# Two layers on one core: an order of its own for every batch, earlier state-space weights, three banks for the first convolution

**Trace summary.** The page is one execution under the profiler, slowest core; times in us unless marked ns, Lnnn a source line. Parts: engine busy times, 40 slices in busy tenths (PEclk is TensorE's granted clock), DMA queues, the critical chain, the costliest instruction groups (busy, mean ns, idle before and its releaser), DMA issues.

```text
span 709.9 us, 13169 instructions
## 1 busy us (share of the span) xinstructions
PE 629.7 (89%) x4344; PEld 562.9 (79%) x4344; DVE 483.9 (68%) x1074; ACT 440.6 (62%) x838; POOL 339.2 (48%) x383
## 2 busy tenths in 40 slices
PE   3677799999999999889647899999999999999993
PEld 2456698999899989878524678889988899899993
DVE  2479968676867667546435998678967788566643
ACT  3666576468646445454645785786949776776442
POOL 1276753645365535413337588355534636662201
PEclk9889999999999999999857999999999999999997
DMA  7600200110011010131300000000000000000000
GB/s 244 218 31 0 90 1 21 42 60 2 5 58 61 1 61 2 61 118 47 147 32 0 1 1 2 1 1 1 1 16 16 2 1 16 17 1 1 17 16 30
DMA packets 12738, 25.62 MB, mean 36 GB/s; under 512 B 4256, under 2 KB 9728, under 8 KB 11392
## 3 DMA queue, kind: packets, MB, share of 16 engines
q1 hardware_dynamic: 12672, 24.78, 9.8%
HBM read 22.62 MB, written 2.16 MB: 35 GB/s over the span
## 4 chain that ended last, share of the span: by engine, by line
PE 76%; DVE 10%; issue 5%; ACT 4%; POOL 2%; DMA 2%; SPq 1%; DVEq 0%; ACTq 0%; POOLq 0%
PE gla_ps L77 17%; PE gla_ps L78 15%; PE gla_ps L79 15%; PE gla_ps L2078 7%; PE gla_ps L2289 6%; PE gla_ps L2211 3%; DVE ssd_cv L1552 2%; PE gla_ps L1970 2%; DMA x_tokens<-in_x 1%; PE gla_ps L2199 1%; PE gla_ps L2222 1%; PE gla_ps L2230 1%; DVE x_lo L1294 1%; PE gla_ps L2190 1%; PE gla_ps L2191 1%
## 5 line engine op out<-in xcount | busy, mean ns | idle before, releaser
L537 POOL TENSOR_TENSOR moe_hf<-moe_hf,moe_spread 128x256 f32<-128x256 f32 x64 | 51.4, 805 | 119.1 <-DVE moe_hf L1475 88.9
L77 PE MATMUL gla_ps<-x_hi,w_moe_hi 128*128 128x256 f32 x320 | 94.3, 295 | 10.6 <-issue 9.4
L78 PE MATMUL gla_ps<-x_lo,w_moe_hi 128*128 128x256 f32 x320 | 90.4, 282 | 0.0
L79 PE MATMUL gla_ps<-x_hi,w_moe_lo 128*128 128x256 f32 x320 | 90.3, 282 | 0.0
L77 PE MATMUL gla_ps<-mlp_x_hi,w_mlp_hi 128*128 128x256 f32 x256 | 76.1, 297 | 0.5 <-issue 0.4
L77 PEld LDWEIGHTS gla_ps<-x_hi,w_moe_hi 128*128 128x128 f32 x320 | 60.8, 190 | 17.9 <-issue 15.8
L892 ACT ACTIVATE moe_hs<-gla_ps 128x256 f32<-128x256 f32 x80 | 30.7, 384 | 69.2 <-PE gla_ps L79 68.5
L1475 DVE TENSOR_TENSOR moe_hf<-gla_ps,moe_hs 128x256 f32<-128x256 f32 x80 | 33.9, 424 | 57.2 <-ACT moe_hs L892 55.9
L78 PE MATMUL gla_ps<-mlp_x_lo,w_mlp_hi 128*128 128x256 f32 x256 | 72.2, 282 | 0.0
L79 PE MATMUL gla_ps<-mlp_x_hi,w_mlp_lo 128*128 128x256 f32 x256 | 72.2, 282 | 0.0
L1552 DVE SCALAR_TENSOR_TENSOR ssd_cv<-gla_ps,conv_taps,ssd_cv 128x511 f32<-128x511 f32 (+2 forms) x72 | 53.7, 746 | 19.5 <-ACT ssd_cv L952 17.8
(11 more groups left out here) (291 smaller groups left out, 2146.9 us busy)
## 6 DMA issues: line engine op xcount, KB each, us to landing
moe_spread<-kept SPq DMA_DIRECT2D x8, 1024.0 KB, 4.7
w_moe_raw<-in_w_moe SPq DMA_DIRECT2D x4, 960.0 KB, 12.1
w_mlp_raw<-in_w_mlp SPq DMA_DIRECT2D x1, 3072.0 KB, 10.4
gla_xT<-in_xT SPq DMA_DIRECT2D x4, 512.0 KB, 4.7
x_tokens<-in_x SPq DMA_DIRECT2D x1, 2048.0 KB, 10.1
out_x<-moe_acc SPq DMA_DIRECT2D x8, 256.0 KB, 2.1
w_ssd_raw<-in_w_ssd SPq DMA_DIRECT2D x1, 1288.0 KB, 5.6
w_ssd_out_raw<-in_w_ssd_out SPq DMA_DIRECT2D x1, 512.0 KB, 6.6
```

The lines of the kernel that those rows point to most:

```text
L77: pe.matmul(out, a[0], b[0], start=start, stop=False)
L78: pe.matmul(out, a[0], b[1], start=False, stop=False)
L79: return pe.matmul(out, a[1], b[0], start=False, stop=stop)
L537: pool.tensor_tensor(hf[:, j % 2, :], hf[:, j % 2, :], spread[:, j - SHARED, :], ALU.mult).then_inc(hw_p.sem, 1)
```

**Timings so far.**

| | before |
|---|---|
| median of 3 runs | 712.98 us (711.33 to 714.88) |
| the profiled execution's own time | 712.02 us |
| its span in the trace | 709.9 us |
| TensorE matmul busy | 629.7 us (89%) |
| VectorE busy | 483.9 us (68%) |
| ScalarE busy | 440.6 us (62%) |
| GpSimd busy | 339.2 us (48%) |
| TensorE in the chain that ended last | 76% |

**Reference program.**

```python
x = hidden_states                                       # [4, 512, 256]
x = layernorm(x + gated_linear_attention(x))            # 4 heads, chunked recurrence
x = layernorm(x + experts(x))                           # 8 experts, 2 per token, and a shared one of two planes
x = layernorm(x + state_space(x))                       # below
x = layernorm(x + gated_mlp(x))                         # 1024 hidden, 8 planes of 128

def state_space(x):
    z, xBC, dt_raw = split(x @ in_proj_w.T)             # 512, 768, 8 columns
    xBC = silu(causal_conv(xBC, conv_w, taps=4) + conv_b)
    dt = softplus(dt_raw + dt_bias)
    Y = ssd_scan(heads(xBC[:512]) * dt, dt * -exp(A_log), B, C) + heads(xBC[:512]) * D
    y = Y * silu(z)
    return (y / rms(y) * norm_w) @ out_proj_w.T
```

**Change tried.**

- The common loop is gone. Each engine's steps are written out with absolute batch numbers, in an order that differs from batch to batch; the waits that protect shared PSUM banks are tables by batch and tile instead of one formula.
- The attention's memory is laid out anew: the output projection's weights get tensors of their own, so that the state-space input weights lie where the attention's projection weights, inputs and some gate tensors were. They are loaded when batch 3's projections are done, and their high part is split in two pieces, of which the convolution waits for the first alone. The output weights are still loaded after batch 3's last attention output.
- The six convolution groups of batch 0 go to banks 0, 2 and 3 in turn; the other batches keep bank 0.
- At the start, the small gate weights are loaded from ScalarE's queue, the first product waits for them alone, the tokens are loaded after the expert weights, and TensorE does 20 matmuls whose results nobody reads. The attention's value and gate weights are split ahead of the scaled output weights.

```diff
-        w_ssd, w_ssd_out = weights(ctx, "right", "w_ssd"), weights(ctx, "right", "w_ssd_out")
+        ssd_out_hi = ctx.enter_context(nc.sbuf_tensor("w_ssd_out_hi", [P, dram["w_ssd_out"].shape[1]], F32R, side="right"))
+        ssd_low = low_parts(ctx, "right", "w_ssd")
+        ssd_hi = ctx.enter_context(nc.sbuf_tensor("w_ssd_hi", [P, dram["w_ssd"].shape[1]], F32R, side="right"))
+        w_ssd, w_ssd_out = [ssd_hi] + ssd_low, [ssd_out_hi] + low_parts(ctx, "right", "w_ssd_out")
-        SSD_PIECE = dram["w_ssd"].shape[1] // 2
+        SSD_PIECES = (0, dram["conv_b"].shape[0] * DC, dram["w_ssd"].shape[1])
+        CV_FIRST = [ps[:, 0, :], ps[:, 2, :], ps[:, 3, :]]
...
+            def load_ssd():
+                sp.wait_ge(x_lo.sem, x_lo.at(BATCH - 1, 1))
+                for s, n in ((z_ps, 1), (q_ps, 1), (k_ps, 1), (v_ps, TILES)):
+                    sp.wait_ge(s.sem, s.at(BATCH - 1, n))
+                sp.dma_start(w_ssd[2][:, :], dram["w_ssd"]).then_inc(in_later, 16)
+            def load_ssd_out():
+                sp.wait_ge(x_out.sem, x_out.at(BATCH - 1, TILES))
+                sp.dma_start(w_ssd_out[2][:, :], dram["w_ssd_out"]).then_inc(in_out, 16)
...
             def later_hi(b, n):
-                act.wait_ge(in_later, 16 * 3)
+                act.wait_ge(in_later, 16 * 2)
+                if n == 0:
+                    act.wait_ge(kl_v.sem, kl_v.at(BATCH - 1, 1))
+                else:
+                    act.wait_ge(x_out.sem, x_out.at(BATCH - 1, TILES))
+                if n == 2:
+                    act.wait_ge(in_out, 16)
...
             def conv_in(b, j):
+                bank = CV if b else CV_FIRST[j % 3]
                 pe.wait_ge(ssd_x_lo.sem, ssd_x_lo.at(b, DC))
-                pe.wait_ge(later_done, 2)
+                pe.wait_ge(later_done, 1)
                 pe.wait_ge(v_v.sem, v_v.at(b, 1))
-                pe.wait_ge(cv_v.sem, cv_v.at(b, j))
+                pe.wait_ge(cv_v.sem, cv_v.at(b, j if b else max(j - 2, 0)))
                 for c in range(DC):
-                    last = split_matmul(pe, CV, wide((j * DC + c) * P, P),
+                    last = split_matmul(pe, bank, wide((j * DC + c) * P, P),
...
-            pe.wait_ge(in_const, 16 * C_PARTS)
+            def stay_awake(n):
+                for _ in range(n):
+                    pe.matmul(ps[:, 7, 0:P], ones[:, :], ones[:, :], start=True, stop=True)
+            pe.wait_ge(consts, 5)
+            stay_awake(1)
+            pe.wait_ge(in_gate, 16 * GATE_PARTS)
...
-            for p in range(FIRST, LAST):
-                conv_in(p - 5, 0)
-                ssd_projected(p - 7, 3)
-                down(p - 2, 1, 8)
-                project_gates(p + 1)
...
+            unit_weights(3, 1)
+            up(3, 1, 0)
+            down(3, 0, 8)
+            x_by_features(0, 0)
+            up(3, 1, 1)
+            down(3, 0, 9)
+            x_by_features(0, 1)
+            up(3, 1, 2)
+            step_sizes(0)
+            up(3, 1, 3)
+            step_sizes_by_tokens(0)
+            tile_gate(0, 0)
+            conv_in(0, 0)
+            up(3, 1, 4)
+            down(3, 1, 0)
+            conv_in(0, 1)
+            down(3, 1, 1)
+            down(3, 1, 2)
+            up(3, 1, 5)
+            conv_in(0, 2)
...
```

More of the change, by code:

```diff
@@ L419, in _ @@
                   .then_inc(in_moe[q], 16)
[L420 to L426, removed]
@@ L427, in _ @@
-            for n, source in (("a_log", "A_log"), ("dt_bias", "dt_bias")):
-                sp.dma_start(small[n][:, :], dram[source].rearrange("(o h) -> o h", o=1).to_broadcast([P, dram[source].shape[0]]))\
-                  .then_inc(arrived["in_small"], 16)
[L430 to L443, removed]
+                if q == 0:
+                    load_x(1)
@@ new lines, in _ @@
+            queries_lo(0, 0)
+            queries_lo(0, 1)
+            queries_lo(0, 2)
+            outputs(0, 0)
+            queries_lo(0, 3)
+            outputs(0, 1)
+            experts_lo(0, 0)
+            norm(0, 0)
+            outputs(0, 2)
+            norm(0, 1)
+            experts_lo(0, 1)
+            queries_lo(1, 0)
+            experts_lo(0, 2)
+            outputs(0, 3)
+            experts_lo(0, 3)
+            weighted(0, 0, 2)
+            weighted(0, 0, 3)
+            queries_lo(1, 1)
@@ new lines, in _ @@
+            norm(1, 1)
+            queries_lo(2, 0)
+            weighted(0, 1, 6)
+            weighted(0, 1, 7)
+            queries_lo(2, 1)
+            outputs(1, 3)
+            weighted(0, 1, 8)
+            unit_norm(0, 0)
+            weighted(0, 1, 9)
+            outputs(2, 0)
+            norm(1, 2)
+            weighted(1, 0, 2)
+            queries_lo(2, 2)
+            weighted(1, 0, 3)
+            weighted(1, 0, 4)
+            unit_norm(0, 1)
+            weighted(1, 0, 5)
+            norm(1, 3)
@@ new lines, in _ @@
+            queries_lo(3, 1)
+            weighted(1, 1, 8)
+            queries_lo(3, 2)
+            weighted(1, 1, 9)
+            outputs(2, 3)
+            norm(2, 2)
+            outputs(3, 0)
+            weighted(2, 0, 2)
+            weighted(2, 0, 3)
+            weighted(2, 0, 4)
+            norm(2, 3)
+            weighted(2, 0, 5)
+            weighted(2, 0, 6)
+            outputs(3, 1)
+            unit_norm(1, 1)
+            weighted(2, 0, 7)
+            norm(3, 0)
+            weighted(2, 0, 8)
@@ new lines, in _ @@
+            ssd_norm(0, 0)
+            values(0, 2)
+            decayed_values(0, 2)
+            rms(0, 1)
+            skipped(0, 2)
+            decayed_state(0, 2)
+            values(0, 3)
+            ssd_norm(0, 1)
+            weights_lo(0, 0)
+            skipped(0, 3)
+            ssd_spread(1, 0, 1)
+            values(1, 0)
+            ssd_spread(1, 0, 0)
+            weights_lo(0, 1)
+            rms(0, 2)
+            weights_lo(0, 2)
+            decayed_values(1, 0)
+            weights_lo(0, 3)
@@ new lines, in _ @@
+            ssd_spread(1, 3, 0)
+            decayed_state(1, 2)
+            ssd_norm(1, 0)
+            skipped(1, 3)
+            values(1, 3)
+            ssd_spread(2, 0, 0)
+            rms(1, 1)
+            ssd_spread(2, 0, 1)
+            values(2, 0)
+            decayed_values(2, 0)
+            ssd_spread(2, 1, 1)
+            skipped(2, 0)
+            rms(1, 2)
+            ssd_norm(1, 1)
+            ssd_spread(2, 1, 0)
+            mlp_unit_norm(0, 0)
+            values(2, 1)
+            rms(1, 3)
@@ new lines, in _ @@
+            ssd_norm(2, 2)
+            values(3, 1)
+            decayed_values(3, 1)
+            ssd_norm(2, 3)
+            ssd_spread(3, 3, 1)
+            rms(3, 0)
+            ssd_spread(3, 3, 0)
+            values(3, 2)
+            decayed_values(3, 2)
+            decayed_state(3, 2)
+            values(3, 3)
+            ssd_norm(3, 0)
+            skipped(3, 2)
+            skipped(3, 3)
+            rms(3, 1)
+            ssd_norm(3, 1)
+            rms(3, 2)
+            mlp_unit_norm(2, 0)
@@ new lines, in _ @@
+            split_x(0)
+            gate_abs(0)
+            gate_exp(0)
+            values_out(0, 0)
+            gate_log(0)
+            values_out(0, 1)
+            decays(0)
+            gates(0, 0)
+            values_out(0, 2)
+            keys_hi(0)
+            decayed_keys(0)
+            decayed_queries(0, 1)
+            split_x(1)
+            values_out(0, 3)
+            keys_to_tokens(0, 0)
+            decayed_queries(0, 2)
+            gates(0, 1)
+            squares(0, 0)
@@ new lines, in _ @@
+            values_out(1, 2)
+            unit_x_hi(0, 0)
+            outputs_hi(0, 2)
+            decayed_keys(1)
+            keys_hi(1)
+            logits(0, 0)
+            keys_to_tokens(1, 0)
+            unit_ratio(0, 0)
+            gate(0, 0, 0)
+            squares(0, 3)
+            split_x(2)
+            unit_weights(0, 0)
+            hidden_hi(0, 0, 0)
+            gate(0, 0, 1)
+            experts_hi(0, 3)
+            hidden_hi(0, 0, 1)
+            gate(0, 0, 2)
+            values_out(1, 3)
@@ new lines, in _ @@
+            outputs_hi(1, 0)
+            hidden_hi(0, 0, 6)
+            gate(0, 0, 7)
+            gate_exp(2)
+            unit_x_hi(0, 1)
+            gate_log(2)
+            values_out(2, 1)
+            gate(0, 0, 8)
+            squares(1, 1)
+            keys_to_tokens(1, 1)
+            hidden_hi(0, 0, 7)
+            logits(0, 1)
+            hidden_hi(0, 0, 8)
+            gate(0, 0, 9)
+            unit_ratio(0, 1)
+            decays(2)
+            gate(0, 1, 0)
+            unit_weights(0, 1)
@@ new lines, in _ @@
+            decayed_queries(2, 1)
+            gate(0, 1, 9)
+            hidden_hi(0, 1, 8)
+            squares(2, 0)
+            gates(2, 1)
+            unit_weights(1, 0)
+            hidden_hi(0, 1, 9)
+            gate(1, 0, 0)
+            unit_out(0, 0)
+            gate(1, 0, 1)
+            hidden_hi(1, 0, 0)
+            hidden_hi(1, 0, 1)
+            gate_abs(3)
```

(420 more changed lines are left out.)

2634 lines of the change are left out of this document (1767 added, 867 removed).

**Predicted.** Where the change acts, it took two stretches as not set by TensorE's work: a middle chain waiting on one bank, and a head of serial loads and attention. 713 - 30 - 15 = 668, less about 3: 665 us, range 640 to 695.

**Effect.** Run time went down by 3.7%.

| | before | after |
|---|---|---|
| median | 712.63 us (711.33 to 714.88, 4 runs) | 686.87 us (686.41 to 687.12, 4 runs) |
| the profiled execution's own time | 712.02 us | 686.41 us |
| its span | 709.9 us | 684.7 us |
| TensorE matmul busy | 629.7 us (89%) | 628.6 us (92%) |

The ratio after to before is 0.9634 (95% interval 0.9609 to 0.966), about 26 us less.

A forecast was written before the change was run, and what follows sets the result against it.

The forecast's parts named there:

- The middle: 319 to 426 us: starting batch 0's convolution chain under the last expert unit, three banks and earlier weights win about 30 of 48 us.
- The three banks as part of it: Batch 0's convolutions, 6.2 us apart on one bank: three banks let matmuls run ahead of the taps; no separate size given.
- The start: Head: first product waits 5.0 us for an unneeded load, and attention shares VectorE and ScalarE with later splits; 15 of some 56 us won.
- VectorE as the limit from 390 to 426 us: 390 to 426 us: this stretch stays bound by VectorE, 33.88 of 36 us busy.
- The dense stretches: Stretches where TensorE issues matmuls densely, such as 248 to 284 us: they gain nothing, as their work is unchanged.
- gaps between batches: Between batches: a fixed order can close gaps worth about 3 us.
- The forecast's way to a slower time: 160 expert passes each lose about 0.4 us, 64 us against 48 won: 729 us; chance of slower by over 0.5% 0.06.

**Why the prediction came out as it did.**

**The main cause of the gain.** The kernel is 26 us faster mainly because of its order: batch 0's state-space convolutions run under the last expert unit, where TensorE has other work while VectorE does the taps, and the first attention loses less. With the three banks, the early weights and the idle matmuls all undone, the new order and its loads at the start alone still take 17.5 of the 26 us (694.7 against 712.2 us). Charge each matmul its usual time from start to start (588.1 us in all, in either trace) and call the rest TensorE's loss, read at equal amounts of work done: by that the middle gives 29.2 us, the start 11.1, and about 14 are given back in the dense stretches.

**The middle, forecast 30 us:** right in size. The loss around the last expert unit and the first state-space tiles fell from 40.8 to 11.6 us. The chain was read rightly as matmul, ScalarE, taps, next matmul, 6.2 us apart: taking the bank away as its cause, alone and in the old order, made the kernel 13.2 us faster. That the size agrees is in part luck: three causes were named together without a price for each, and one of them turned out to be worth nothing in this order. Part of the gain is TensorE's clock. Before, it was granted 0.69 of it in 355 to 390 us, and an estimate from its 20.36 busy us there is that this cost 10 us at most.

**The three banks as part of it:** wrong for the kernel as changed. The forecast let order, banks and early weights add up to the middle's gain. In the new order the kernel with one bank takes 687.35 us, with three 686.87. The groups are spread under expert planes there, and the wait for a bank is filled with other work. The early weights do matter: with them loaded late the kernel took 690.18 us, 3.3 more, and ScalarE stood 3.75 us at them with expert gates behind.

**The start, forecast 15 us:** over-sized, 11.1 by the loss at equal work, and its first reason failed. That reason was that the first product waits 5.0 us for a small load it does not need. It now waits for its own loads alone, and starts later. Before and after (start, us, what, idle before it and what ended that):

```profile
5.03 1.22 PE L1896 MATMUL gla_ps<-gla_am 16*128 16x128 f32 x4 [5.03 <-DMA gla_gnorm<-in_gnorm]
13.13 0.77 PE L77 MATMUL gla_ps<-x_hi,gla_w_hi 128*128 128x512 f32 x1 [6.88 <-issue]
```

```profile
6.67 1.22 PE L2976 MATMUL gla_ps<-gla_am 16*128 16x128 f32 x4 [2.78 <-DMA gla_am<-in_Wgk]
12.60 0.48 PE L77 MATMUL gla_ps<-x_hi,gla_w_hi 128*128 128x512 f32 x1
```

The projections behind it begin only 0.5 us earlier. The rest was won behind that, inside the first attention: TensorE's wait for the scaled queries (`gla_qf`) fell from 4.0 us to 0.7, and a wait of 3.5 us for the low part of batch 1's inputs (`x_lo`) is gone. The idle matmuls have 2.4 us of the 11 at most (0.23 instead of 0.43 us from one projection to the next). How much of the others comes from the loads' order and how much from the steps' was not separated.

**VectorE as the limit from 390 to 426 us:** it stayed the limit, some 35 us earlier. The work that TensorE did in those 36.0 us takes 36.6 us in the kernel after, from 354.6 to 391.2 us. VectorE was busy 33.88 of the 36 us before (94%) and is busy 32.56 of the 35 us from 355 to 390 now (93%).

**The dense stretches, forecast to gain nothing since their work is unchanged, and 3 us for gaps between batches:** this is the step that failed by most. Unchanged work is not unchanged time where lists are strictly in order. Between 200 and 240 us of work done the loss rose from 5.5 to 9.5 us, and from 340 us of work to the end from 5.2 to 15.1. In the first of the two, TensorE waited 1.8 us for VectorE's weights of the experts, where it waited 0.2 before, and then had half its clock:

```profile
PE gla_ps L3117 <- DVE moe_combine L2056: 1.8, 1, 1.8
247.70:251.10 3.40, 3.40 (x16) 3.11 (x15) 0.85 (x2) 1.67 (x4) 0.00 (x0) 0.50 0.54 178
```

In the second, the chain that ended last shows one such stall of the kernel after (start, us, what):

```profile
408.79 3.35 DVE ssd_m L2146
412.13 0.34 DVE moe_h_lo L2228
412.46 0.67 DVE ssd_cv L2128
413.13 0.03 issue
413.16 0.76 DVE ssd_cv L2128
413.92 0.02 issue
413.94 0.76 DVE ssd_cv L2128
414.70 0.14 issue
414.84 0.64 PE gla_ps L77
```

VectorE does 3.35 us of state-space masks and only then the taps that free bank 0; TensorE's next convolution of batch 2 waits 2.48 us, in front of MLP work in its list. Three more waits of TensorE, of 1.4 to 2.2 us, stand at 483, 515 and 575 us. In three stretches the kernel before had TensorE busy throughout:

```profile
461.00:497.00 36.00, 35.96 (x248) 32.28 (x247) 27.64 (x48) 27.66 (x50) 18.95 (x19) 1.00 0.00 1
497.00:532.00 35.00, 35.00 (x255) 31.31 (x254) 27.52 (x58) 24.02 (x47) 15.42 (x19) 1.00 0.03 9
568.00:603.00 35.00, 35.00 (x264) 32.85 (x263) 31.21 (x58) 24.65 (x48) 18.20 (x19) 1.00 0.03 8
```

The kernel after shows, with other work in the same windows:

```profile
461.00:497.00 36.00, 34.52 (x235) 30.53 (x234) 24.96 (x47) 24.86 (x48) 19.59 (x21) 0.95 0.03 8
497.00:532.00 35.00, 33.07 (x234) 29.69 (x232) 26.99 (x49) 29.16 (x47) 19.25 (x20) 1.00 0.03 9
568.00:603.00 35.00, 32.80 (x246) 30.12 (x246) 20.84 (x46) 23.11 (x44) 18.94 (x22) 1.00 0.05 16
```

With the old order put in from 404 us on, the loss behind 340 us of work fell to 4.9 us, so the stalls belong to the order; but 9.2 us were lost where the order changed, and the time (684.4 us) is not clear of 686.9. With the old order from 457 us on it was the same (685.4 us). What is shown is where the gain went; whether another order would keep it is not.

The forecast's way to a slower time, state-space work ahead of the expert planes in the lists of ScalarE and VectorE, was priced at 64 us. Between 20 and 240 us of work, mostly expert planes, the loss grew by 4.6 us. Such queueing did cost time, but more of it in the MLP's stretches.

In sum the terms were 30 + 15 + 3 = 48 us forecast. By the loss they came out as 29.2 + 11.1 won and 15 lost (4.0, 9.9, and 0.6 twice in between), 25.2 us, the difference of the two spans. So of the 22.8 us that are missing, 15.1 were lost in stretches forecast to lose nothing, 3.9 are missing at the start, 3 are the gaps that did not close, and 0.8 are missing in the middle. That is why 687 us lies in the upper part of the range of 640 to 695.

**What to carry to other kernels.**

A wait on one buffer can be removed by more buffers or by giving the engine other work meanwhile; the two do not add up (13.2 us for the banks in the old order, 0.5 in the new). When an order is rewritten, price the stretches that were dense as well: here 14 of the 40 us won were lost again there. Compare traces at equal work done, not at equal time, or moved work reads as gain and loss.

**What the runs showed of the hardware.**

A wait of TensorE can cost more than itself. After it stood 2.48 us, up to 414.84 us, the convolution's matmuls of 512 columns came 0.43 us apart, where they come 0.23 apart at the full clock; the granted clock of 404 to 418 us is 0.89:

```profile
404.00:418.00 14.00, 11.52 (x62) 9.39 (x62) 12.03 (x16) 9.58 (x18) 13.65 (x8) 0.89 0.00 1
```

Of the full 2.4 GHz the engine had 1.2 for part of that stretch. The six matmuls of the group alone cost 6 x 0.20 = 1.2 us more by it. After the wait of 1.49 us that ended at 484.93, matmuls of 256 columns likewise came 0.21 us apart from 487.5 to 489.8 us, where they come 0.12 apart at the full clock. After the waits of 1.44 us at 515 and 2.20 us at 575 they stayed at 0.12.

Idle matmuls can buy the higher clock for the first products. With the first idle ones and the small products ahead of them, the twelve projections from 12.60 us came 0.23 us apart; with the small products alone, 0.43. They were worth 2.4 us there. By the time that 20 us of work were done, 0.5 to 2.4 us of that were left, by execution.
